# 64-column weights in every matmul, and upper and lower blocks taken one by one

### Which function is being tuned?

```python
x_drop = x * (u >= 0.1) / 0.9
x1 = layernorm(x + adj @ x_drop)
deg = clip(sum(adj, axis=1) + 1, 1)
h_neigh = (adj @ x1 + x1) / deg
out = relu(concat([x1, h_neigh], axis=1) @ W + b)
out = out / max(norm(out, axis=1), 1e-12)
return layernorm(x1 + out)
```

### What does the change do?

An L block now takes eight 64-column matmuls instead of four 128-column ones: x_drop into the half of `UP` at partitions 0 to 63, x1 into `LOW`, which is now partitions 64 to 127 of its bank, one after the other in turn. `join_low`, which added the lower blocks' share of the first product on VectorE, is gone with its semaphore. The 128-column matmuls of `turn_back` and `times_w` are cut into halves too. `RUN` goes from 2 to 1, so `spread` alternates single events.

```diff
-RUN = 2
+RUN = 1
+UP_HALVES = {"U": (0, 1, 0, 1), "L": (0, 0, 0, 0), "CU": (1, 1, 1, 1), "C": ()}
...
-        LOW = [psum[:, 1, :], psum[:, 3, :]]
+        LOW = [psum[D:2 * D, 1, :], psum[D:2 * D, 3, :]]
...
-            def join_low(k):
-
-                dve.wait_ge(up_out, k + 1)
-                nc.vector.tensor_tensor(agg1[0:D, :], LOW[k % 2][0:D, :], agg1[0:D, :],
-                                        ALU.add).then_inc(joined, 1)
...
                 for c in range(TPB):
-                    cols = slice(c * P, (c + 1) * P)
-                    nc.tensor.matmul(NAT[:, c * D:(c + 1) * D], agg1[:, cols], ident_two[:, :],
-                                     start=True, stop=True)
+                    for h in range(2):
+                        nodes = slice(c * P + h * D, c * P + (h + 1) * D)
+                        nc.tensor.matmul(NAT[h * D:(h + 1) * D, c * D:(c + 1) * D], agg1[:, nodes],
+                                         ident_two[:, :], start=True, stop=True)
...
                         v = next(use)
-                        blk = arrived(v)
                         x1_known(v.j)
-                        for t in range(TPB):
-                            done = nc.tensor.matmul(LOW[k % 2], feats[:, v.j * TPB + t, :], blk[:, t, :],
+                        for t, _ in enumerate(up(k, v, UP_HALVES["L"], seen, todo)):
+                            done = nc.tensor.matmul(LOW[k % 2], feats[:, v.j * TPB + t, D:2 * D],
+                                                    adj_slots[:, v.slot, t, :],
                                                     start=not lows, stop=lows == lows_todo - 1)
```

More of the change, by code:

```diff
@@ L210, in graph_layers_kernel @@
         low_out = sem("low_out")
-        joined = sem("joined")
         nat_done = sem("nat_done")
@@ L299, in _ @@
                     half = (k % 2) * D
-                    nc.scalar.copy(agg2[half:half + D, k // 2, :], LOW[k % 2][D:2 * D, :]).then_inc(low_out, 1)
+                    nc.scalar.copy(agg2[half:half + D, k // 2, :], LOW[k % 2]).then_inc(low_out, 1)
                 act.wait_ge(ln_var, k + 1)
@@ L431, in _ @@
                 for e, ev in enumerate(events[k]):
-                    if e == 1 and k >= 2:
-                        join_low(k - 1)
                     if e == EARLY and k >= 1:
@@ L445, in _ @@
                 fold_rows(k)
-            join_low(NB - 1)
             norm_rows(NB - 1)
@@ L558, in turn_back @@
                 if k >= 1:
-                    pe.wait_ge(joined, k)
                     pe.wait_ge(nat_read, k)
@@ L563, in turn_back @@
                 for c in range(TPB):
-                    cols = slice(c * P, (c + 1) * P)
-                    nc.tensor.matmul(NAT[:, c * D:(c + 1) * D], agg1[:, cols], ident_two[:, :],
-                                     start=True, stop=True)
+                    for h in range(2):
+                        nodes = slice(c * P + h * D, c * P + (h + 1) * D)
+                        nc.tensor.matmul(NAT[h * D:(h + 1) * D, c * D:(c + 1) * D], agg1[:, nodes],
+                                         ident_two[:, :], start=True, stop=True)
                 pe.wait_ge(folded, k + 1)
                 for c in range(TPB):
-                    done = nc.tensor.matmul(NAT[:, TPB * D + c:TPB * D + c + 1], sums_folded[:, c * P:(c + 1) * P],
-                                            ones[:, :], start=True, stop=True)
+                    for h in range(2):
+                        nodes = slice(c * P + h * D, c * P + (h + 1) * D)
+                        done = nc.tensor.matmul(NAT[h * D:(h + 1) * D, TPB * D + c:TPB * D + c + 1],
+                                                sums_folded[:, nodes], ones[:, :], start=True, stop=True)
                 done.then_inc(nat_done, 1)
@@ L580, in _ @@
                 for ev in events[k]:
-                    for h in ((0, 1, 0, 1) if ev[0] == "U" else (1, 1, 1, 1) if ev[0] == "CU" else ()):
+                    for h in UP_HALVES[ev[0]]:
                         todo[h] += 1
@@ L588, in _ @@
                     if ev[0] == "U":
-                        for done in up(k, next(use), (0, 1, 0, 1), seen, todo):
+                        for done in up(k, next(use), UP_HALVES["U"], seen, todo):
                             pass
@@ L609, in _ @@
                         one = column(COL[g % 2], vs[0], fresh, True)
-                        two = (up(k, vs[1], (1, 1, 1, 1), seen, todo) if ev[0] == "CU"
+                        two = (up(k, vs[1], UP_HALVES["CU"], seen, todo) if ev[0] == "CU"
                                else column(COL[g % 2], vs[1], fresh, True))
@@ L640, in times_w @@
                     for c in range(TPB):
-                        done = nc.tensor.matmul(psum[:, 2 * (q % 2) + par, c * P:(c + 1) * P],
-                                                operands[:, par, c * P:(c + 1) * P],
-                                                w_par[:, par, :], start=True, stop=True)
+                        for h in range(2):
+                            nodes = slice(c * P + h * D, c * P + (h + 1) * D)
+                            done = nc.tensor.matmul(psum[h * D:(h + 1) * D, 2 * (q % 2) + par, c * P:(c + 1) * P],
+                                                    operands[:, par, nodes],
+                                                    w_par[:, par, :], start=True, stop=True)
                 done.then_inc(z_done, 1)
```

### What did one profiled run look like?

How to read it: one execution, slowest core, us unless ns; L and a number is a source line. 1 busy time by engine, 2 the same in 40 slices (tenths; PEclk the granted TensorE clock), 3 DMA queues, 4 the chain that set the end, 5 groups by cost and what they waited for, 6 DMA issues and landing times.

```text
span 1035.7 us, 9405 instructions
## 1 busy us (share of the span) xinstructions
PE 970.7 (94%) x3648; PEld 385.4 (37%) x3648; DVE 786.3 (76%) x876; ACT 49.6 (5%) x97; POOL 1.8 (0%) x10
## 2 busy tenths in 40 slices
PE   4769699999999999999999999999999999998994
PEld 1122233333343433334343343433433444444442
DVE  1799999999997978777594864865855796927776
ACT  2100000000000000000000000000000000001111
POOL 0000000000000000000000000000000000000000
PEclk9889799999999999999999999999999999999998
DMA  9999886989998889998889979879699886888941
GB/s 370 408 421 421 329 361 261 396 311 401 347 382 361 342 344 384 371 373 323 364 347 388 397 287 396 332 312 424 245 385 417 296 315 224 340 312 350 420 150 31
DMA packets 57661, 353.08 MB, mean 341 GB/s; under 512 B 14352, under 2 KB 14352, under 8 KB 15376
## 3 DMA queue, kind: packets, MB, share of 16 engines
q1 hardware_dynamic: 49296, 350.38, 85.2%
q10 hardware_dynamic: 8320, 2.10, 0.9%
HBM read 350.36 MB, written 2.10 MB: 340 GB/s over the span
## 4 chain that ended last, share of the span: by engine, by line
PE 76%; DVE 18%; issue 2%; DMA 2%; SPq 1%; ACT 0%; DVEq 0%
PE psum L598 38%; PE psum L551 22%; PE psum L542 11%; DVE sums L367 8%; DVE sums L368 7%; DMA adj_slots<-in_u 2%; PE psum L641 1%; PE psum L565 1%; PE psum L569 1%; PE psum L628 1%; DVE sums L365 1%; SPq L252 1%; SPq L239 0%; DVE sums_folded L375 0%; DVE work L387 0%
## 5 line engine op out<-in xcount | busy, mean ns | idle before, releaser
L598 PE MATMUL psum<-adj_slots,feats 128*128 128x512 f32 x960 | 425.4, 597 | 0.8 <-DMA adj_slots<-in_adj 0.8
L367 DVE TENSOR_TENSOR sums<-sums,adj_slots 128x1024 f32<-128x1024 f32 x240 | 293.4, 1222 | 19.0
L368 DVE TENSOR_TENSOR sums<-sums,adj_slots 128x1024 f32<-128x1024 f32 x240 | 294.0, 1225 | 8.2
L542 PE MATMUL psum<-adj_slots,feats 128*64 128x512 f32 x1088 | 271.0, 619 | 24.8 <-DMA adj_slots<-in_adj 15.1
L598 PEld LDWEIGHTS psum<-adj_slots,feats 128*128 128x128 f32 x960 | 178.2, 190 | 240.5 <-issue 238.8
L551 PE MATMUL psum<-adj_slots,feats 128*64 128x512 f32 x1088 | 259.3, 600 | 6.3 <-DVE feats L410 6.2
L542 PEld LDWEIGHTS psum<-adj_slots,feats 128*64 128x64 f32 x1088 | 79.7, 141 | 185.3 <-issue 144.1
L551 PEld LDWEIGHTS psum<-adj_slots,feats 128*64 128x64 f32 x1088 | 80.5, 138 | 169.7 <-issue 158.8
L425 DVE TENSOR_TENSOR agg<-psum,agg 128x512 f32<-128x512 f32 (+1 forms) x49 | 33.8, 689 | 112.2 <-PE psum L551 101.0
L297 ACT COPY agg<-psum 128x512 f32<-128x512 f32 x16 | 9.4, 586 | 588.8 <-PE psum L542 459.9
L565 PE MATMUL psum<-ident_two,agg 128*128 128x64 f32 x128 | 17.7, 283 | 9.6 <-issue 9.6
(11 more groups left out here) (48 smaller groups left out, 182.8 us busy)
## 6 DMA issues: line engine op xcount, KB each, us to landing
adj_slots<-in_adj SPq DMA_DIRECT2D x330, 1024.0 KB, 7.1
adj_slots<-in_x SPq DMA_DIRECT2D x4, 512.0 KB, 14.7
adj_slots<-in_u SPq DMA_DIRECT2D x4, 512.0 KB, 15.4
out<-feats ACTq DMA_DIRECT2D x8, 256.0 KB, 3.6
w_par<-in_w SPq DMA_DIRECT2D x6, 16.0 KB, 16.8
bias<-in_b SPq DMA_DIRECT2D x1, 32.0 KB, 14.0
```

The source lines that it names most:

```text
L367: then(nc.vector.tensor_tensor(sums[:, :], sums[:, :], left, ALU.add))
L368: nc.vector.tensor_tensor(sums[:, :], sums[:, :], right, ALU.add).then_inc(summed, 1)
L542: yield nc.tensor.matmul(UP[k % 2][h * D:(h + 1) * D, :], feats[:, v.j * TPB + t, 0:D], blk[:, t, :], start=not seen[h], stop=not todo[h])
L598: done = nc.tensor.matmul(LOW[k % 2], feats[:, v.j * TPB + t, :], blk[:, t, :], start=not lows, stop=lows == lows_todo - 1)
```

### What were the times without the change?

| | before |
|---|---|
| median time of 3 runs | 1036.22 us |
| span of the profiled execution | 1035.7 us |
| PE busy | 970.7 us (94%), 3648 matmuls |
| DVE busy | 786.3 us (76%) |
| ACT busy | 49.6 us (5%) |
| DMA | 353.08 MB, mean 341 GB/s |
| L598, 128-column matmuls of the L blocks | 960, 425.4 us busy |
| L542 and L551, 64-column matmuls | 2176, 530.3 us busy |
| chain that ended last | PE 76%, DVE 18%, DMA 2% |

### Did it help?

The edit saved 2.5% of the run time.

The kernel after takes 1011.6 us (median of 4 runs, 1010.32 to 1011.75), the kernel before on the same chip 1037.04 us: a ratio of 0.9747, 95% interval 0.9733 to 0.9761, or 25.4 us less. The forecast was 1023 us, from 1013 to 1034 us: the direction held, the size did not.

A forecast was written before the change was run, and what follows sets the result against it. PE was taken to set the pace from about 300 to 900 us, VectorE before. Width changes 13 us and joins 3 us sum to 16 us, less 3 us for late blocks: 1023 us, range 1013 to 1034 us.

The forecast's parts named there:

- The price of a change of width: On PE, 0.15 to 0.20 us saved per change between 64 and 128 columns; 13 us over the 600 us PE paces.
- Two readings behind that price: From PE's timeline: 30 wide matmuls in 13.07 us, giving 0.429 us each plus 0.20 us; five changes in 40 us.
- That eight narrow matmuls cost what four wide ones do: L blocks on PE: 0.214 us per 64-column matmul, 0.429 us per 128-column one, so eight for four is even.
- The halved matmuls of the turn-back I take as even: Turn-back on PE: cutting its 128-column matmuls into halves was taken to change nothing.
- The join on VectorE: Joins of 0.68 us each go; some five fall where VectorE sets the pace, 3 us saved.
- 3 us taken off for blocks that have not landed: DMA engines already 92 to 95% busy, so a faster PE meets blocks not landed; 3 us off the gain.
- The strongest way to the other side: Single alternation bunches loads, PE waits 26 us more against 16 us gained, near 1046 us; slower by over 0.2%: 0.10.

### Why was the prediction right in direction and too small?

The change gained 25.4 us (1037.04 to 1011.6 us) where 13 us were forecast. Two savings on TensorE, which has hardly any idle time from 300 to 900 us, make nearly all of it: with every matmul 64 columns wide it no longer pays for changes between the two widths, some 14 us, and its small matmuls, the turn-back and the product with W, run faster in halves, 9.6 us. The forecast had the first and put the second at nothing.

- **The price of a change of width: right.** The prediction took 0.15 to 0.20 us a change from the timeline, 13 us in all. With the lower blocks alone left on 128 columns, and the turn-back and W matmuls halved, the kernel took 1026.78 us, 15.2 us over the kernel after; that holds the join on VectorE too, which put back by itself cost 1.6 us, so some 14 us stay for the width. The trace says the same another way: between the ends of steps 5 and 15 the kernel after gained 11.6 us outside the turn-backs, and the kernel before has 65 changes of width there, 0.18 us each. The cross-check ran the other way: single alternation alone in the kernel before means more changes of width, and took 1045.31 us, 7.6 us more than before; the timeline there shows 0.16 to 0.20 us a change. The Trainium skill, "TensorEngine Tiling (Array Packing)", section "Tiling Modes", says that changing the tiling mode, "not just tile", drains the TensorE. The traces agree as far as a price goes: a change between 128 and 64 columns costs 0.16 to 0.20 us, while the two 64-column halves alternate at 0.43 us a pair with nothing added. That it is a drain, no trace here shows.
- **Two readings behind that price were off, without harm.** The run of 30 wide matmuls was cut by the end of the 40 us looked at, so its 13.07 us reach to no next start. A whole run of 16 takes 435.38 - 428.32 = 7.06 us to the next start, which with 3.63 us for a run of 8 gives the same 0.43 us a matmul and 0.20 us a change. The 40 us also hold a sixth change, at 702.17 us, which was not counted.
- **That eight narrow matmuls cost what four wide ones do: right.** The pairs of a lower block start 0.43 us apart after the change, as the 128-column matmuls did, with PE's granted clock at 1.00 in both.
- **"The halved matmuls of the turn-back I take as even": wrong, and the main error.** With those and the W matmuls halved in the kernel before, and nothing else changed, it took 1026.78 us beside 1036.39 us: 9.6 us. A turn-back took 1.70 to 1.81 us in the trace of before, between the ends of steps 5 and 15, and takes 0.91 us after; put back wide in the kernel after, it took 1.88 us and the kernel 1024.21 us, 12.6 us more, of which two changes of width per step are a part. The W matmuls add little: 16 wide ones held PE from 956.54 to 958.52 us (1.98 us) before, 32 halves from 957.97 to 959.72 us (1.75 us) after, eight times, so at most 1.8 us. The price of the wide turn-back stood in the timeline of before, outside the rows that the forecast quoted, and was never divided out. Its second group starts 0.94 us after the first, eight matmuls at 118 ns with a change of width among them (0.83 us, 104 ns each, where there was none), and the 64-element products cost about as much as the one-element ones (0.87 us). So their price is not the length of what they stream. The second group of sixteen halves starts 0.47 us after the first, 29 ns each.
- **The join on VectorE: too large.** The prediction put 3 us on it, five joins of 0.68 us in the steps that VectorE paces. An unused addition of the same shape and place, put back into the kernel after, cost 1.6 us in the times (1013.22 us, which is not clear of the spread of 1010.32 to 1011.75 and 1011.72 to 1015.32 us) and 1.9 us in the trace, 0.8 us of which stand there before the first addition. No lag is added after 350 us. So the join cost at most some 2 us, and that it cost anything is not shown.
- **3 us taken off for blocks that have not landed: did not come.** PE waits 15.4 us for blocks at its first matmul line after, 15.1 us before, and between 300 and 900 us it has no gap worth the name (at most 0.24 us of idle time in any 100 us). The DMA engines' share was 0.92 to 0.95 in the windows that the forecast looked at; 421 GB/s between 50 and 100 us, beside 373 GB/s at 500 to 600 us, show that there was room.
- **The strongest way to the other side, that single alternation bunches the loads: did not happen.** Runs of two put back in the kernel after gave 1012.09 us, 0.5 us more, within the spread of the runs. The alternation neither helps nor harms by more than that once there is one width; with two widths it costs 7.6 us.

The sum by what was measured: 14 us for the width in the lower blocks, 9.6 us for the halved small matmuls, 1.6 us for the join, 25 us together against 25.4. The 14 us are what the other terms leave of the two runs, so this sum closes by its making. What checks it is the trace: of 26.0 us, 11.6 us are gained outside the turn-backs and 8.5 us in them between the ends of steps 5 and 15, 1.7 us in the closing groups, where the product with W stands, and 4.2 us by the end of step 5. Of those 4.2 us the wide turn-back put back gives 1.7 us; how the rest divides between join and changes of width stays open. The forecast's sum before its deduction was 16 us and lacked the second term.

Why a half is so much cheaper is partly shown by the weight loads (PEld) of the same turn-backs, before and then after:

```profile
358.66 0.97 PEld L569 LDWEIGHTS psum<-ones,sums_folded 128*128 128x128 f32 x8
359.55 0.30 PEld L598 LDWEIGHTS psum<-adj_slots,feats 128*128 128x128 f32 x2
```

```profile
301.55 0.14 PEld L557 LDWEIGHTS psum<-ident_two,agg 128*64 128x64 f32 x2 [0.29 <-issue]
302.38 0.55 PEld L563 LDWEIGHTS psum<-ones,sums_folded 128*64 128x64 f32 x16
302.85 0.20 PEld L534 LDWEIGHTS psum<-adj_slots,feats 128*64 128x64 f32 x4
```

Eight wide loads start in 359.55 - 358.66 = 0.89 us, 111 ns apart, much as the matmuls do. Sixteen half loads start in 302.85 - 302.38 = 0.47 us, 29 ns apart on average, though one of them lasts 138 ns in the profile: two stand within 0.14 us, so the loads of the two halves overlap, a pair every 58 ns. The Trainium skill, "TensorE: Matmul & The Clock Gate", section "LDWEIGHTS (loading the stationary operand)", gives a load's time as its columns divided by 1.2, in ns: 107 ns for 128 columns, 53 ns for 64. The spacing in the traces agrees with both, 111 ns and 58 ns, if the two halves load side by side; the durations that the profile gives to a single load (200 and 209 ns wide, 138 and 154 ns half) are longer. That it is the load that sets the pace of these matmuls is inferred from the equal spacing; no run here changes the load alone.

### What carries over to other kernels?

Read the price of a change of weight width from runs of two lengths in the timeline, and count the changes on the engine that sets the pace; with one width, the order of the work can be chosen for other reasons. Then divide out the small matmuls too, start to start: when one that streams 1 element costs as much as one that streams 64, what is streamed doesn't set the price, and halving its weights can pay although the count doubles. Do not wave such a group through as even because it is a small share of the engine's time (16 turn-backs of some 1.75 us, about 3% of the span): 0.85 us in each of ten steps was a third of this gain.

### What did the runs show of the hardware?

- 128-column matmuls that stream 64 elements or 1 element start 104 to 118 ns apart (the upper figure with a change of width in it); 64-column ones that alternate between the two halves of the output partitions start 29 ns apart, so the pair that does the same work takes 58 ns. Their weight loads have the same spacing, and those of the two halves overlap.
- The price of a change of width is paid once per change whatever the length of the run: 0.16 us for a run of eight 64-column matmuls of 512 elements, 0.20 us for one of eight 128-column ones, and the same at 16. Where it falls on the short matmuls of a wide turn-back it is less: 0.94 us for the first group behind a 64-column run, 0.83 us behind a 128-column one.
- The group of L565 has a mean duration of 283 ns for a matmul, and that of L557 222 ns, though the work of a turn-back fell by half in time. Durations of overlapping matmuls say little; the starts do.
